# A closing of its own for the last two iterations of a transformer layer kernel

## The edit

Iterations B and B+1 are replaced on four engines by one list each, `closing()`. The sums of the ReLUs from unit 2 of batch 6 on get a buffer of their own each (`end_sums`, in the place of `hT`) instead of two in turn, and x1 of the last batch one of its own. On TensorE `ffn_out(LAST - 1)` is split: two of its four row blocks stand behind the attention product, two behind the transposes. In the last batch the base products of units 0 and 1 precede the first LoRA matmul, and the output product is done unit by unit for all four row blocks, in four banks, from unit 3 on. There VectorE instead of ScalarE makes the high half of the ReLU sums. The last rows are gated, added and stored in four blocks of 256 columns. The attention product of the last batch runs over seven pairs of block 0 and of block 2 before the last pair. GpSimd's subtractions for the query weights are moved before those for the ReLU sums. The statistics of the norm are taken half by half.

```diff
 G_BANKS = (2, 5, 4, 5)
 FFN_BANKS = (4, 6, 5)
 OUT_BANKS = (6, 7)
+LAST_FFN_BANKS, LAST_OUT_BANKS = (4, 0, 5), (6, 7, 1, 3)
 K_BANKS = (6, 5)
 REST_BANK = 6
...
         z_s = sb("z_s", [ZR, T], F16)
         x_rest = x_in
         x1 = wv_flat[:, 0:2 * T].rearrange("p (a b) -> p a b", b=D)
+        x1_last = wv_flat[:, 2 * T:4 * T].rearrange("p (a b) -> p a b", b=D)
+        end_sums = hT[:, :, :, :, :].rearrange("p b s c t -> p (b s c t)").bitcast(F32).rearrange("p (n t) -> p n t", t=T)
         row_a = sb("row_a", [P, 2, D])
         row_g = sb("row_g", [P, D])
         o_s = xhat2[1][:, :, :, :].rearrange("p s a b -> p (s a b)").bitcast(F32).rearrange("p (a b) -> p a b", b=D)
...
             if not isinstance(value, int) or value > 0:
                 engine.wait_ge(semaphore, value)
+        def end_sum(b, f):
+            return end_sums[:, FC * (b - B + 2) + f, :]
         def late_weight(k):
             part = slice(k % 2, k % 2 + 1) if k < 4 else slice(FC // 2 * (k % 2), FC // 2 * (k % 2 + 1))
...
                 sp.wait_ge(s_out, 16)
             load_x(0)
-            for b in range(B + 2):
+            for b in range(B + 1):
                 if b < B:
                     turn_hi(b, 0)
                     turn_lo(b, 0)
...
                     load_row_a(0)
                     load_row_g(0)
                     load_k(1)
-            sp.wait_ge(s_out, 16 * (B + 1))
+            for j in range(TC):
+                sp.wait_ge(s_of, 2 * LAST + j + 1)
+                sp.dma_start(ov[LAST][:, j, :], o_s[:, j, :]).then_inc(s_out, 16)
+            sp.wait_ge(s_out, 16 * (B + TC))
         @block.gpsimd
...
             iteration(2)
             with pool.Fori(3, B) as i:
                 iteration(i)
-            iteration(B, att=False)
-            iteration(B + 1, att=False, wrap=False)
+            def end_relu_lower(b, f):
+                pool.wait_ge(s_rh, 8 * b + f + 1)
+                lower(relu_sum[:, LO, f, :], end_sum(b, f), relu_sum[:, HI, f, :]).then_inc(s_rs, 1)
+            def closing():
+                weight_float(LAST, 5)
+                weight_lower(LAST, 5)
+                relu_lower(LAST - 1, 1)
+                weight_float(LAST, 6)
+                weight_lower(LAST, 6)
+                end_relu_lower(LAST - 1, 2)
+                weight_float(LAST, 7)
+                weight_lower(LAST, 7)
+                x_plus_row(LAST, 0)
+                x_plus_row(LAST, 1)
+                for f in range(3, FC):
+                    end_relu_lower(LAST - 1, f)
+                ln_power(B + LAST)
+                h_lower(B + LAST, 0, h2)
+                h_lower(B + LAST, 1, h2)
+                for f in range(FC):
+                    end_relu_lower(LAST, f)
+            closing()
         @block.tensor
...
             iteration(2)
             with pe.Fori(3, B) as i:
                 iteration(i)
-            iteration(B, att=False)
-            iteration(B + 1, att=False, wrap=False)
+            def last_base(u):
+                if u >= 3:
+                    pe.wait_ge(s_rf, 8 * LAST + u - 2)
+                dst = bank[LAST_FFN_BANKS[u % 3]]
+                for a in range(3):
+                    st, mv = PARTS[a]
+                    for c in range(DC):
+                        pe.matmul(dst[:, :], wi_s[:, st, c, u * P:(u + 1) * P], h2T[:, mv, c, :], start=(a == 0 and c == 0), stop=False)
+            def last_first(u):
+                if u == 0:
+                    pe.wait_ge(s_ze, LAST + 1)
+                pe.matmul(bank[LAST_FFN_BANKS[u % 3]][:, :], lora_first[:, u * P:(u + 1) * P], z_s[:, :], start=False, stop=True).then_inc(s_f0, 1)
+            def last_delta(u):
+                pe.wait_ge(s_r0, 8 * LAST + u + 1)
+                pe.matmul(bank[LAST_FFN_BANKS[u % 3]][:, :], lora_delta[:, u * P:(u + 1) * P], z_s[:, :], start=False, stop=True,
+                          skip_group_check=True).then_inc(s_f1, 1)
+            def last_out(f):
+                if f == 0:
+                    pe.wait_ge(s_of, 2 * LAST)
+                pe.wait_ge(s_rs, 8 * LAST + f + 1)
+                for j in range(TC):
+                    for a in range(3):
+                        st, mv = PARTS[a]
+                        op = pe.matmul(bank[LAST_OUT_BANKS[j]][:, 0:D], relu_sum[:, st, f, j * P:(j + 1) * P], wo2_s[:, mv, f, :],
+                                       start=(f == 0 and a == 0), stop=(f == FC - 1 and a == 2))
+                    if f == FC - 1:
+                        op.then_inc(s_o, 1)
+            def last_attention(j, pairs, first=False, turned=False):
+                if first:
+                    pe.wait_ge(s_rf, 8 * LAST - 1)
...
+                if turned:
+                    pe.wait_ge(s_th[1], 16 * 4 * B)
+                    pe.wait_ge(s_tl[1], 16 * 4 * B)
+                for p in pairs:
+                    for a in range(3):
+                        st, mv = PARTS[a]
+                        op = pe.matmul(bank[Y_BANKS[j // 2]][:, (j % 2) * D:(j % 2 + 1) * D], attw[:, st, p, j * P:(j + 1) * P], g_s[:, mv, p, :],
+                                       start=(p == 0 and a == 0), stop=(p == PR - 1 and a == 2))
+                if j % 2:
+                    op.then_inc(s_y, 1)
+            def closing():
+                score(LAST, 6)
+                pe.wait_ge(s_ge, 8 * B)
+                unit(LAST - 1, 2)
+                delta(LAST - 1, 1)
+                diag(LAST, 7)
+                unit(LAST - 1, 3)
+                delta(LAST - 1, 2)
+                score(LAST, 7)
+                for u in range(4, FC):
+                    unit(LAST - 1, u)
+                    delta(LAST - 1, u - 1)
+                last_attention(0, range(PR - 1), first=True)
+                delta(LAST - 1, 7)
+                pe.wait_ge(s_rf, 8 * LAST)
+                last_attention(2, range(PR - 1))
+                last_attention(0, range(PR - 1, PR), turned=True)
+                last_attention(1, range(PR))
+                last_attention(2, range(PR - 1, PR))
+                last_attention(3, range(PR))
+                ffn_out(LAST - 1, 0)
+                ffn_out(LAST - 1, 1)
+                h2_transpose(LAST, 0)
+                h2_transpose(LAST, 1)
+                ffn_out(LAST - 1, 2)
+                ffn_out(LAST - 1, 3)
+                lora_in(LAST)
+                last_base(0)
+                last_base(1)
+                last_first(0)
+                last_first(1)
+                last_delta(0)
+                for u in range(2, FC):
+                    last_base(u)
+                    last_first(u)
+                    last_delta(u - 1)
+                    if u >= 3:
+                        last_out(u - 3)
+                last_delta(7)
+                last_out(5)
+                last_out(6)
+                last_out(7)
+            closing()
         @block.scalar
...
             iteration(2)
             with act.Fori(3, B) as i:
                 iteration(i)
-            iteration(B, att=False)
-            iteration(B + 1, att=False, wrap=False)
+            def last_relu_first(u):
+                act.wait_ge(s_f0, 8 * LAST + u + 1)
+                act.wait_ge(s_rf, 8 * LAST + u - 1)
+                act.activation(relu0[u % 2], bank[LAST_FFN_BANKS[u % 3]][:, :], ACT.Relu, scale=val_abs[:, 0:1]).then_inc(s_r0, 1)
+            def last_relu_second(u):
+                dst = bank[LAST_FFN_BANKS[u % 3]][:, :]
+                act.wait_ge(s_f1, 8 * LAST + u + 1)
+                act.activation(dst, dst, ACT.Relu, scale=val_abs[:, 1:2]).then_inc(s_r1, 1)
+            def end_relu_hi(b, f):
+                act.wait_ge(s_rf, 8 * b + f + 1)
+                act.activation(relu_sum[:, HI, f, :], end_sum(b, f), ACT.Copy).then_inc(s_rh, 1)
+            def closing():
+                weight_hi(LAST, 4)
+                relu_second(LAST - 1, 1)
+                relu_first(LAST - 1, 2)
...
+                relu_second(LAST - 1, 7)
+                for f in range(3, FC):
+                    end_relu_hi(LAST - 1, f)
+                h2_copy(LAST, 0)
+                h2_copy(LAST, 1)
+                z_copy(LAST)
+                last_relu_first(0)
+                for u in range(1, FC):
+                    last_relu_first(u)
+                    last_relu_second(u - 1)
+                last_relu_second(7)
+            closing()
         @block.vector
...
             iteration(2)
             with dve.Fori(3, B) as i:
                 iteration(i)
-            iteration(B, att=False)
-            iteration(B + 1, att=False, wrap=False)
+            def end_relu_sums(b, f, banks):
+                dve.wait_ge(s_r1, 8 * b + f + 1)
+                dve.scalar_tensor_tensor(out=end_sum(b, f), in0=bank[banks[f % 3]][:, :], scalar=val_pair[:, 0:1], in1=relu0[f % 2],
+                                         op0=ALU.mult, op1=ALU.add).then_inc(s_rf, 1)
+            def last_y_rows(k):
```

(90 more changed lines are left out.)

## What the kernel has to compute

```python
h = layernorm(x) * (1 + ca) + sa
qp, kp = softmax_kernel(h @ Wq, P), softmax_kernel(h @ Wk, P)     # exp features
ctx = einsum('bhnm,bhne->bhme', kp, h @ Wv)
att = einsum('bhme,bhnm,bhn->bhne', ctx, qp, 1 / (qp @ kp.sum(n)))
x = x + ga * (att @ Wo + bo)
h = layernorm(x) * (1 + cb) + sb
for k in range(2):
    out += val[k] * (relu(h @ wi + (h @ A[k]) @ B[k]) @ wo)
x = x + gb * out
```

## The kernel as it stood

| what | value |
|---|---|
| median of 3 runs | 908.73 us |
| profiled execution, its time / its span | 907.77 us / 906.0 us |
| TensorE busy | 825.4 us, 91% |
| VectorE / ScalarE / GpSimd busy | 640.7 / 481.0 / 484.3 us |
| mean granted TensorE clock | 0.957 |
| last matmul ends | about 901.5 us |
| last store issued | 902.94 us, the span ends at 906.0 us |
| one ReLU from a bank, ScalarE | 0.66 to 0.69 us |
| one weighted sum, VectorE | 0.75 us |
| one cast 128x512 to float16, VectorE / one `lower`, GpSimd | 0.42 us / 1.15 us |

### Its profile

The page is one execution under the profiler, slowest core; times in us unless marked ns, Lnnn a source line. Parts: engine busy times, 40 slices in busy tenths (PEclk is TensorE's granted clock), DMA queues, the critical chain, the costliest instruction groups (busy, mean ns, idle before and its releaser), DMA issues.

```text
span 906.0 us, 17600 instructions
## 1 busy us (share of the span) xinstructions
PE 825.4 (91%) x6217; PEld 523.3 (58%) x6217; DVE 640.7 (71%) x1345; ACT 481.0 (53%) x803; POOL 484.3 (53%) x393
## 2 busy tenths in 40 slices
PE   4699999999999979958599999999999999997876
PEld 3244555645456446735458658577586685773734
DVE  4856556374563964585798998998989989897412
ACT  3464636456364544342484683865837838557152
POOL 3553425243252323254587585886866868867222
PEclk9889999999999999868799999999999999999979
DMA  8500000000000000122141340432502404224000
GB/s 303 170 23 24 1 24 24 0 23 0 23 0 23 1 1 1 25 39 76 23 98 33 76 107 13 88 81 50 118 19 68 104 12 108 60 59 98 1 30 24
DMA packets 82717, 46.41 MB, mean 51 GB/s; under 512 B 71826, under 2 KB 75994, under 8 KB 82674
## 3 DMA queue, kind: packets, MB, share of 16 engines
q1 hardware_dynamic: 82674, 45.84, 20.1%
HBM read 24.79 MB, written 4.25 MB: 32 GB/s over the span
## 4 chain that ended last, share of the span: by engine, by line
PE 34%; issue 23%; POOL 21%; DVE 15%; ACT 5%; DMA 1%; POOLq 0%; DVEq 0%; SPq 0%; ACTq 0%
PE bank L638 8%; PE bank L654 6%; POOL kexp L473 6%; POOL w L473 4%; POOL work L535 3%; PE bank L904 3%; DVE xhat L1362 3%; POOL xhat L473 3%; PE bank L806 2%; PE bank L856 2%; PE bank L886 2%; POOL rstd L477 2%; PE bank L871 1%; POOL wkp_s L473 1%; PE bank L630 1%
## 5 line engine op out<-in xcount | busy, mean ns | idle before, releaser
L473 POOL TENSOR_TENSOR kexp<-scores,kexp 128x1024 f16<-128x1024 f32 x32 | 69.9, 2185 | 116.7 <-ACT kexp L1088 116.7
L473 POOL TENSOR_TENSOR wkp_s<-sq_f,wkp_s 128x512 f16<-128x512 f32 x64 | 82.5, 1290 | 82.4 <-DVE wkp_s L1544 82.4
L1386 DVE TENSOR_REDUCE kdg<-sq_f 128x8 f32<-128x512 f32 x64 | 43.8, 684 | 90.8 <-ACT sq_f L1078 90.8
L806 PE MATMUL bank<-hT,wq_s 128*128 (+1 forms) x384 | 100.8, 403 | 0.0
L638 PE MATMUL bank<-wk_s,hT 128*128 128x512 f16 x384 | 96.3, 388 | 3.8 <-issue 3.8
L886 PE MATMUL bank<-xhat,wi_s 128*128 128x512 f16 x384 | 95.3, 385 | 4.0 <-DVE wk_s L1644 2.6
L473 POOL TENSOR_TENSOR kexp<-wk_s,kexp 128x512 f16<-128x512 f32 x64 | 76.4, 1203 | 36.3 <-ACT kexp L1192 36.3
L638 PE MATMUL bank<-wkp_s,hT 128*128 128x512 f16 x384 | 95.5, 386 | 0.0
L904 PE MATMUL bank<-wo_s,kexp 128*128 128x256 f16 x768 | 89.8, 275 | 1.5 <-DVE wk_s L1644 1.5
L654 PE MATMUL bank<-kexp,xhat 128*128 128x512 f16 x384 | 89.0, 379 | 1.6 <-POOL kexp L473 0.9
L856 PE MATMUL bank<-featT,scores 128*128 128x256 f16 x768 | 87.7, 272 | 2.3 <-DVE wk_s L1644 2.2
(11 more groups left out here) (171 smaller groups left out, 1694.4 us busy)
## 6 DMA issues: line engine op xcount, KB each, us to landing
x_in<-in_L_attn_x SPq DMA_DIRECT2D x16, 512.0 KB, 3.4
out_x<-xhat SPq DMA_DIRECT2D x8, 512.0 KB
work<-k_scratch SPq DMA_DIRECT2D x7, 512.0 KB, 3.9
scores<-w SPq DMA_TRANSPOSE x128, 2.5
row_a<-rows_scratch SPq DMA_DIRECT2D x8, 256.0 KB, 3.4
hT<-in_wk_t SPq DMA_DIRECT2D x1, 1024.0 KB, 6.2
featT<-in_L_attn_Wk SPq DMA_DIRECT2D x1, 1024.0 KB, 8.7
kexp<-in_L_attn_Wq SPq DMA_DIRECT2D x1, 1024.0 KB, 7.9
```

What stands on the lines that cost most here:

```text
L473: return pool.tensor_tensor(out, value, hi, ALU.subtract)
L806: op = pe.matmul(bank[PROJ_BANKS[p % 2]][:, :], wq_s[:, st, c, p * P:(p + 1) * P], hT[:, b, mv, c, :], start=(a == 0 and c == 0), stop=(a ...
L1386: dve.tensor_reduce(kdg[s % 2][:, :], heads(sq_f[s % 2][:, :]), AX.X, ALU.add).then_inc(s_kdg, 1)
```

## On the chip

Faster: a run takes 1.6% less time than it did.

The kernel after takes 893.6 us (median of 4 runs, 892.47 to 894.56) against 908.11 us of the kernel before beside it: the ratio is 0.9838, 95% interval 0.981 to 0.9865, or 14.5 us. The prediction was 894.5 us, 890.5 to 900. The profiled execution has a span of 891.0 us where the one before had 906.0.

What follows compares the result with a forecast made beforehand. TensorE, with holes, was taken to bound the last 70 us. Gains of 4.8 + 3.4 + 1.4 + 3.3 + 1.2 + 1.7 less 1.1 made 14.7 us, 908.7 to 894.0; 894.5 us was expected, range 890.5 to 900.

Steps and rivals of the forecast that it cites:

- The attention product was to start 1.7 us earlier: Before the attention product: GpSimd's reordering frees the query product, which waited 1.12 us and took 1.55; 1.7 us gained.
- Of 5.25 us of idling around the norm 4.8 were to go: Before transposes and LoRA product: batch 6's output product, half behind the norm, half behind copy and lowering, fills TensorE's idling.
- 3.4 us back from the clock: LoRA product and units 0 and 1: with TensorE kept busy they run at full clock; 3.4 us gained.
- The wait for z, 1.4 us: Behind the LoRA product: base products of two units cover TensorE's wait for z; 1.4 us gained.
- The sum of 4.5: Last batch's units and output product: 3.3 us from filled idle time, 1.2 from clock 1.00 instead of 0.80.
- the terms came to 9.3 us: LoRA product to last matmul: 3.4 from clock, 1.4 wait for z, 3.3 idle among units, 1.2 output-product clock.
- Four row steps and stores instead of one half: At the kernel's end: four small row steps and stores are added, costing about 1.1 us.
- The strongest way to slower: From the LoRA product on: unit-wise waits keep TensorE at 0.50 clock, 26 us become 52, ending about 917 us.

## Looking back

### Why the prediction was right, and which terms were not

The kernel went from 908.1 to 893.6 us, 14.5 us; 894.5 was forecast. The main cause is the output product of batch 6 that now stands behind the last attention block and behind the transposes, where TensorE had waited for the norm: with those four row blocks alone put back the kernel took 899.4 us, 5.8 us more, and 6.83 us more in its trace, half of what the two kernels differ by there. In the trace of that run 3.9 us of it are the hole (a wait of 3.75 us ahead of the LoRA product, none in the kernel after) and 3.0 us the clock, which is granted at 0.50 behind it. The other parts: with the output product of the last batch put behind the last unit's sum, and its high halves on ScalarE again, the kernel took 898.98 us, 5.4 us more; with the wait for z (what the LoRA product leaves for the units) put ahead of the base products 895.5 us, 1.9 us more. Counted in the profiled executions from the attention product to the end, where the scatter of the front part drops out, the three are 6.83, 5.05 and 1.60 us, 13.48 us together, and the two kernels differ by 13.49 us there. That the two agree so closely is chance: the three runs touch neither a wait that the change added in the attention product (1.54 us more), nor the norm's shorter chain (1.09 us less), nor the row steps at the end (0.26 us more), nor the start of units 0 and 1, and these happen to cancel.

- The attention product was to start 1.7 us earlier, because GpSimd takes the query weights before the ReLU sums. It starts 1.51 us earlier, and the query product takes 1.13 us instead of 1.55 with its wait gone. Right by the traces: from VectorE's last multiplication of an output row block by its gate ahead of the closing it is 29.06 and 29.07 us in the two executions with the old order and 27.55 or 27.56 in the six with the new one. No run undid the order alone.
- Of 5.25 us of idling around the norm 4.8 were to go. They did (0.41 us is left), but from the attention product to the LoRA product only 3.51 us came out. The step that failed is that nothing was added on the path there: the diff's own wait for the sum of batch 6's last unit, ahead of block 2 of the attention product, cost 1.54 us. With this wait taken out, that stretch is 1.71 us shorter, so the term would have been 5.2. Nor was all of the idling closed by moved matmuls: with batch 6's output product put back, the transposes still waited only 0.41 us. From the end of the last attention matmul to the transposes it is 5.65 us there and in the kernel after, and 6.74 before; this 1.09 us lies in the norm's chain on VectorE, which now takes half of the statistics before the attention product ends (0.75 us of them are left behind it instead of 1.41) and starts on the last rows at once instead of 0.5 us later. That part is read from the traces; no run undid it.
- The LoRA product and the first units were to get 3.4 us back from the clock. With 54 useless matmuls in the holes of the kernel before and nothing else changed, it ran 4.1 us faster by the medians and 3.4 by the traces. Right. The Trainium skill, page "TensorE: Matmul & The Clock Gate", section "What's actually happening", says that the throttled state is the default and that activity releases it, 1.2 GHz against 2.4; these traces agree: the same six LoRA matmuls took 2.79 us at 0.50 behind the idle 3.75 us, 1.50 us at 1.00 behind the useless matmuls and 1.46 us at 1.00 behind the moved ones.
- The wait for z, 1.4 us, was to be covered by two units' base products. With the wait put ahead of them the hole measured 1.40 us and the stretch from the attention product to the end 1.60 us more. Right by the traces.
- 3.3 us were to come from output matmuls filling the idle time among the units, and 1.2 from the clock at the start of the output product. The sum of 4.5 was a little small (5.05 by the traces), and the mechanism was mixed up: of the idle time that was counted as lying among the units, 3.42 us were two holes behind the base products of the last unit, in the kernel before:

```profile
887.34 0.39 PE L891 MATMUL bank<-z_s,lora_delta 96*128 96x512 f16 x1 [1.88 <-ACT wk_s L1181]
889.27 12.18 PE L904 MATMUL bank<-wo_s,kexp 128*128 128x256 f16 x96 [1.54 <-DVE wk_s L1644]
```

- With the output product moved behind all units, but waiting unit by unit, the kernel lost only 1.56 us in the trace: a unit alone takes 2.12 us against 1.7 us of matmuls. With that product also waiting for the last sum, and ScalarE making the high halves, it lost 3.49 us more, of which 2.05 us are the wait and 1.35 us come from the clock, 0.88 on average over the product (12.00 us for 96 matmuls instead of 10.65). Most of this term is thus a hole of two microseconds ahead of the product and the clock that goes with it, not the interleaving. Moving the high halves to VectorE did nothing for the unit's length, which was 2.12 us on either engine. Only at the end did it count: in the run with them on ScalarE one of them stood ahead of the last ReLU, and the wait was 0.5 us longer than the 1.54 us of the kernel before.
- From the LoRA product to the last matmul the terms came to 9.3 us and 10.2 were measured. Part of the 0.9 us may lie at the start: with both base products done early the ReLU of unit 1 follows that of unit 0 at once (both within 1.27 us, from 862.87), where it had come 2.88 us later (870.98 to 873.86). No run took that apart, so it stays an argument.
- Four row steps and stores instead of one half were to cost 1.1 us. From the last matmul to the end it is 4.76 us instead of 4.50, 0.26 us. VectorE ends its row steps 2.4 us behind the last matmul instead of 1.4, but from there to the end it is 2.3 us instead of 3.1. The term was too large; no run undid the four stores.

The misses, 1.5 us too much ahead of the LoRA product (1.3 around the norm and 0.2 at the start) and 1.8 us too little behind it (0.9 to the last matmul and 0.8 at the end), cancelled. The forecast of 894.5 us owes some of its closeness to that. The strongest way to slower, that the unit-wise waits would leave gaps that keep the clock at 0.50, did not come about: the units run at 1.00 with 3.04 us each, of which TensorE is busy nearly all (16.04 of 16.60 us).

### What to carry to other kernels

Price a hole in TensorE's work twice: the idle time, and what the matmuls behind it lose when the clock is granted at half; in this kernel the second was nearly as large as the first (3.0 against 3.9 us). A filler has to be work that waits for nothing on the path, and it belongs behind the matmuls that start the chain, not before them. Before splitting a product up to fill small gaps, look whether it only waits for too much: letting it wait piece by piece and start at once brought most of 3.5 us here, the interleaving another 1.6 (both by the traces). And read the waits that a new list adds as closely as those that it takes away.

### What the runs showed of the hardware

The clock did not need a long hole to fall. Before the output product, an idle time of 0.99 us, one matmul and 2.05 us of idle time were followed by a clock of 0.50 at the start of the product and 1.35 us of loss; with a hole of 1.00 us and one matmul alone ahead of it, the product ran at 1.00. A single hole of 1.40 us behind the LoRA product cost no clock, and neither did the two of 1.54 us in the attention product, with 2.7 us between them. The hole of 3.75 us was followed by 0.50 for all six matmuls of the LoRA product and more behind them.

The length of a hole alone does not tell either. In the kernel before, the attention product stands behind a hole of 2.25 us, longer than the 2.05 us above, and the clock stayed at 1.00 in it and behind it:

```profile
831.51 1.47 PE L886 MATMUL bank<-xhat,wi_s 128*128 128x512 f16 x6 [1.23 <-DVE wk_s L1644]
...
835.66 2.47 PE L856 MATMUL bank<-featT,scores 128*128 128x256 f16 x21 [2.25 <-DVE wk_s L1644]
```

```profile
830.00:835.00 5.00, 2.18 (x9) 0.70 (x8) 3.19 (x7) 3.54 (x7) 4.06 (x5) 1.00 0.43 87
835.66:838.00 2.34, 2.34 (x22) 2.07 (x22) 0.00 (x0) 0.28 (x1) 1.29 (x2) 1.00 0.51 100
```

Between the holes of 1.23 and 2.25 us there TensorE worked for 1.9 us; between those of 0.99 and 2.05 us it did one matmul of 0.39 us. What decides between the two cases was not measured.

The granted clock also differs between executions far ahead of the change. Busy time from 440 to 500 us, first the kernel after, then the run without the added wait, whose list is the same there:

```profile
440.00:500.00 60.00, 54.90 (x456) 38.01 (x457) 53.72 (x112) 35.69 (x65) 44.75 (x39) 0.93 0.26 56
```

```profile
440.00:500.00 60.00, 58.31 (x478) 40.54 (x479) 53.90 (x112) 37.16 (x69) 44.59 (x40) 0.96 0.24 54
```

The second execution reached the attention product 3.5 us earlier and ended at 885.8 us, 5.2 us before the kernel after; 3.5 us of the 5.2 are not the edit's. What sets this I did not find out. A comparison of two single spans at this size misleads unless both are counted from a common landmark behind that stretch.
